# Grouped-query attention with four rotary jobs in flight and the transposes ahead of the scores

## The chip, the cores and the metric

One core of one Trainium2 chip runs the whole kernel. The metric is the device time of one execution in microseconds (us); the lower, the better.

## The reference

The input is two sequences of 512 tokens with 256 features (1024 tokens in all, in fp32). Four stages follow each other, each of the form `x = x + f(layernorm(x))`: a latent attention with 16 heads, the block "ffn", a small multi-head attention, and the block "ffn" again with the same weights. The change touches only the first half of "ffn", so it runs twice:

```python
h = _rmsnorm(hidden_states, ln1_w)
q = _rope((h @ Wq).reshape(B, S, 32, 128))
k = _rope((h @ Wk).reshape(B, S, 4, 128))
v = (h @ Wv).reshape(B, S, 4, 128)
k, v = repeat(k, 8), repeat(v, 8)          # 8 query heads share a key head
scores = einsum('bqhd,bkhd->bhqk', q, k) / sqrt(128), causal
o = einsum('bhqk,bkhd->bqhd', softmax(scores), v) @ Wo
x = resid + o
```

The second half of "ffn" is a mixture of 32 experts on the normalised `x`.

## The kernel before

Every product that must keep fp32 accuracy is made of three fp32r matmuls (`split_product`, L53 to L55): hi times hi, hi times lo, lo times hi, where "hi" is a rounded copy of a tile made by ScalarE (ACT) and "lo" is what is left, made by VectorE (DVE) or GpSimd (POOL).

`gqa_phase` is the attention of "ffn". In the profile its tiles are called `f0g_...` in the first "ffn" and `f1g_...` in the second. Its order of work is written out by hand for each engine, with counting semaphores between the engines. It has two parts.

**The start.** The list `GQA_START` orders 11 rotary jobs (8 for keys "k", 3 for queries "q"), 8 value projections "v", the second half of the norm "n", and the four score tiles "s" of unit 0. A rotary job n takes this way: TensorE (PE) projects into a PSUM bank (`rotate_pe`), DVE multiplies by the cosines (`rotate_cos`, L1112), ACT copies the two halves crosswise (`rotate_swap`, L1119 and L1120), POOL multiplies by the sines (`rotate_sin`, L1125), DVE adds (`rotate_full`, L1131), ACT makes "hi" (`rotate_hi`, L1138), and DVE or POOL makes "lo" (`rotate_lo`, L1143). The two temporaries of a job come from `temps`, which has 3 slots (`GQA_SLOTS`); a job's swap waits for the "lo" of the job three before it. ACT takes `rotate_hi` of a job right after the swap of the next one. In the same stage ACT and POOL also split the eight 128-column parts of Wq (`wq_hi_split` L1180, `wq_lo_split` L1185), one behind each rotary job. ACT begins the phase with two weight splits and only then takes the square root for the norm (`norm.root`, L965).

**The units.** 64 units U follow (4 key heads, 2 sequences, 8 query heads), each of four query tiles t of 128 rows. In the loop body of U, PE does for each t: the causal scores of unit U+1 (three fp32r products and one bf16 product with the mask, L258), then the transposes of the normalised probabilities of unit U (`turn`, L293, t+1 of them). With t = 0 it also projects the query of unit U+3 (tile `X`), with t = 1 and 3 it multiplies unit U-1's probabilities with the values (tile `O`), and with t = 1 and 2 it multiplies unit U-2's result with Wo (tiles `acc`):

```python
for t in range(QT):
    if U + 1 < GQA_UNITS:
        scores(pe, U + 1, t)
    a.turn(pe, U, U % 2, t)
```

The other engines follow it. DVE takes for each t the row maximum of U+1 (L263), the lo part of the transposed tile (L313) and the reciprocal of the row sums (L279). With t = 0 it also has `take_lo` of U-2 (L1285, it frees `O` for the next product with the values), `rotate_lo` of the query of U+2 (L1143) and `rotate_cos` of the query of U+3; with t = 3 it has `rotate_full`. ACT takes the hi part (L307) and the exponentials (L273), POOL the normalisation (L286), the sines, and for the first 8 units the residual (L980). Every 8 units the two `acc` banks are added to `y` by DVE (`flush`, L1275): bank 0 at t = 3 of the unit after the last product, bank 1 at t = 1 of the next. Both wait until all four tiles of the last product are done. The next group's first product waits for the two flushes. Wo comes through four buffers `wo_raw` in rows 2 and 3 of the scratch tile `spare`; a load is issued when the fourth one before it is split.

Between the start and unit 0, PE waits for the "lo" of the last two rotary jobs.

## Time and profile before

| | us |
|---|---|
| median of 3 runs | 2689.75 (2689.74 to 2690.07) |
| the profiled execution | 2690.82, its span 2689.0 |
| first "ffn" attention, norm to last flush | 515 to 1124 |
| of it the start, up to the first scores of unit 1 | 515 to 577.7 |
| second "ffn" attention | 1755 to 2364 |
| PE busy, whole span | 91% |
| DVE, ACT, POOL busy, whole span | 69%, 56%, 49% |

A time is the position in the span in us. A row of the timeline gives the start, the length, the engine, the line, the operation and the tiles that it writes and reads; "[9.13 <-DVE ...]" says that the engine stood idle for 9.13 us before it, and what released it. A row of busy times gives the stretch, its length, then the busy us and the number of instructions of PE, PEld (weight loads), DVE, ACT and POOL, then PE's granted clock as a share of full speed, the DMA share and GB/s. Matmul ends are modelled and longer than the pace at which matmuls follow each other, so a short pause of PE shows only in the distance between two starts.

### The profile page before, as it was taken

What the parts mean: (1) busy time and instruction counts of PE and PEld (TensorE: products, weight loads), DVE (VectorE), ACT (ScalarE), POOL (GpSimd) and SP (SyncE); (2) the same over time, 40 slices, a digit from 0 to 9 for tenths busy, and PEclk for the clock granted to TensorE, in tenths of its full rate; (3) what the DMA queues carried; (4) which work ended last, traced back from release to release, by engine and by line L of the source; (5) the groups of instructions that cost most, each with busy time, mean ns of one, the idle gap of its engine ahead of it and who ended that gap; (6) DMA issues with size and microseconds to landing.
All of it is one profiled execution on the core that took longest, in us unless ns stands there. A gap on an engine that the chain in (4) does not pass through costs nothing. (4 is left out here: it accounts for less than half of the span.)

```text
span 2689.0 us, 48739 instructions
## 1 busy us (share of the span) xinstructions
PE 2459.6 (91%) x14504; PEld 2058.0 (77%) x14504; DVE 1846.8 (69%) x3953; ACT 1511.9 (56%) x3729; POOL 1323.0 (49%) x1362
## 2 busy tenths in 40 slices
PE   5899999779999999789996999969999999969998
PEld 2788888658888888678885676757888888858887
DVE  5788888667777777645555565667777777745555
ACT  2566666467777777433332454556777777623333
POOL 1566666367757575223333333447756666503332
PEclk7899999889999999889998798979999999979999
DMA  1000000100101000023331000011000000013332
GB/s 35 14 9 12 10 9 11 41 14 23 30 3 31 3 15 1 13 92 109 109 109 46 1 1 1 0 41 30 21 15 19 15 17 2 1 58 109 109 109 84
DMA packets 100587, 92.46 MB, mean 34 GB/s; under 512 B 12050, under 2 KB 90178, under 8 KB 100420
## 3 DMA queue, kind: packets, MB, share of 16 engines
q1 hardware_dynamic: 100420, 90.45, 10.8%
q8 instruction: 79, 1.29, 0.2%
q14 instruction: 88, 0.72, 0.1%
HBM read 89.09 MB, written 1.32 MB: 34 GB/s over the span
## 5 line engine op out<-in xcount | busy, mean ns | idle before, releaser
L286 POOL TENSOR_TENSOR f0g_prob<-f0g_prob,f0g_rinv 128x128 f32<-128x128 f32 (+3 forms) x256 | 212.4, 830 | 172.0 <-DVE f0g_rinv L279 171.8
L286 POOL TENSOR_TENSOR f1g_prob<-f1g_prob,f1g_rinv 128x128 f32<-128x128 f32 (+3 forms) x256 | 212.4, 830 | 171.6 <-DVE f1g_rinv L279 171.5
L273 ACT ACTIVATE f0g_prob<-f0g_S,f0g_negmax 128x128 f32<-128x128 f32 (+3 forms) x256 | 136.1, 532 | 120.9 <-DVE f0g_negmax L263 119.2
L273 ACT ACTIVATE f1g_prob<-f1g_S,f1g_negmax 128x128 f32<-128x128 f32 (+3 forms) x256 | 136.1, 532 | 120.8 <-DVE f1g_negmax L263 119.1
L1728 POOL TENSOR_TENSOR f0e_scaled<-f0e_gate,f0e_weight 128x512 f32<-128x512 f32 x66 | 85.4, 1293 | 240.3 <-ACT f0e_gate L1715 237.4
L1728 POOL TENSOR_TENSOR f1e_scaled<-f1e_gate,f1e_weight 128x512 f32<-128x512 f32 x66 | 85.4, 1294 | 239.6 <-ACT f1e_gate L1715 236.7
L286 POOL TENSOR_TENSOR a_prob<-a_prob,a_rinv 128x512 f32<-128x512 f32 x128 | 133.3, 1041 | 132.0 <-DVE a_rinv L279 129.1
L313 DVE TENSOR_TENSOR f0g_pt_lo<-f0g_T,f0g_pt_hi 128x128 fp32r<-128x128 f32 (+3 forms) x256 | 123.2, 482 | 68.8 <-ACT f0g_pt_hi L307 68.8
L313 DVE TENSOR_TENSOR f1g_pt_lo<-f1g_T,f1g_pt_hi 128x128 fp32r<-128x128 f32 (+3 forms) x256 | 123.3, 482 | 68.1 <-ACT f1g_pt_hi L307 68.0
L286 POOL TENSOR_TENSOR b_prob<-b_prob,b_rinv 128x128 f32<-128x128 f32 (+3 forms) x128 | 91.9, 720 | 135.9 <-DVE b_rinv L279 135.7
L263 DVE TENSOR_REDUCE f1g_negmax<-f1g_S 128x1 f32<-128x128 f32 (+3 forms) x256 | 121.9, 476 | 5.2 <-PE f1g_S L258 5.2
L263 DVE TENSOR_REDUCE f0g_negmax<-f0g_S 128x1 f32<-128x128 f32 (+3 forms) x256 | 121.9, 476 | 5.0 <-PE f0g_S L258 4.9
L307 ACT CAST f0g_pt_hi<-f0g_T 128x128 fp32r<-128x128 f32 (+3 forms) x256 | 110.0, 430 | 26.1 <-PE f0g_T L293 23.4
L307 ACT CAST f1g_pt_hi<-f1g_T 128x128 fp32r<-128x128 f32 (+3 forms) x256 | 109.9, 430 | 25.6 <-PE f1g_T L293 23.0
L1721 ACT CAST f0e_a_hi<-f0e_inner 128x512 fp32r<-128x512 f32 x66 | 41.0, 621 | 142.8 <-DVE f0e_inner L1736 142.8
L1721 ACT CAST f1e_a_hi<-f1e_inner 128x512 fp32r<-128x512 f32 x66 | 41.0, 621 | 142.8 <-DVE f1e_inner L1736 142.8
L293 PE MATMUL f0g_T<-ident_sb,f0g_prob 128*128 128x128 f32 x640 | 113.9, 276 | 0.1
L307 ACT CAST b_pt_hi<-b_T 128x128 fp32r<-128x128 f32 (+3 forms) x128 | 54.6, 427 | 105.7 <-PE b_T L293 105.3
L293 PE MATMUL f1g_T<-ident_sb,f1g_prob 128*128 128x128 f32 x640 | 113.6, 275 | 0.1
L1131 DVE TENSOR_TENSOR hT<-hT 128x512 f32<-128x512 f32 x138 | 102.0, 739 | 12.9 <-POOL hT L1125 12.9
L1125 POOL TENSOR_TENSOR hT<-hT,f1g_sin 128x512 f32<-128x512 f32 x69 | 89.9, 1303 | 27.9 <-ACT hT L1120 27.7
L1125 POOL TENSOR_TENSOR hT<-hT,f0g_sin 128x512 f32<-128x512 f32 x69 | 89.9, 1303 | 27.8 <-ACT hT L1120 27.7
(495 smaller groups left out, 9704.4 us busy)
## 6 DMA issues: line engine op xcount, KB each, us to landing
f0e_weight<-w_table SPq DMA_DIRECT2D x33, 512.0 KB, 3.6
f1e_weight<-w_table SPq DMA_DIRECT2D x33, 512.0 KB, 3.7
hT<-in_L_ffn_Wo SPq DMA_DIRECT2D x64, 128.0 KB, 2.1
f0g_wq_raw<-in_L_ffn_Wq SPq DMA_DIRECT2D x32, 128.0 KB, 2.2
f0m_raw<-in_L_ffn_Wg SPq DMA_DIRECT2D x32, 128.0 KB, 2.1
f0m_raw<-in_L_ffn_Wu SPq DMA_DIRECT2D x32, 128.0 KB, 2.2
f0m_raw<-in_L_ffn_Wd SPq DMA_DIRECT2D x32, 128.0 KB, 2.2
f1g_wq_raw<-in_L_ffn_Wq SPq DMA_DIRECT2D x32, 128.0 KB, 2.2
```

What stands on the lines that cost most here:

```text
L263: dve.tensor_reduce(self.negmax[:, 4 * par + t:4 * par + t + 1], self.S[t % 2][:, 0:self.used(t)], AX_X, ALU.max, negate=True).then_inc(se ...
L273: act.activation(self.prob_part(par, t, 0, self.used(t)), self.S[t % 2][:, 0:self.used(t)], ACT.Exp, bias=bias[:, n], accum_out=self.rowsu ...
L286: pool.tensor_tensor(part, part, self.rinv[:, n].broadcast_to([P, w]), ALU.mult).then_inc(self.normed.sem, 1)
L293: ins = pe.transpose(self.T[t % 2][:, kt * P:(kt + 1) * P], self.prob_part(par, t, kt * P, (kt + 1) * P), self.c.ident[:, :])
L307: act.copy(dst, src).then_inc(self.pt_hi_done.sem, 1)
L313: dve.tensor_tensor(dst, src, hi.bitcast(F32), ALU.subtract).then_inc(self.pt_lo_done.sem, 1)
L1125: pool.tensor_tensor(temp(n)[1], temp(n)[1], sin[:, :], ALU.mult).then_inc(sin_done.sem, 1)
L1131: dve.tensor_tensor(temp(n)[1], temp(n)[0], temp(n)[1], ALU.add).then_inc(full_done.sem, 1)
L1721: act.copy(a_hi[half][:, :], inner[half][:, :]).then_inc(a_hi_done.sem, 1)
L1728: pool.tensor_tensor(scaled[half][:, :], gate[half][:, :], weight[slot][:, half * 512:half * 512 + 512], ALU.mult).then_inc(weighed.sem, 1)
```

## The change

Four things change in `gqa_phase`, and nothing in what is computed.

1. The start has four slots instead of three (the fourth uses rows of `y`, free until the residual is written). ACT's `rotate_hi` and the "lo" parts follow one job later, and DVE takes the sum of the previous job ahead of the "lo". The splits of Wq parts 5, 6 and 7 move out of the start into units 0, 1 and 2. ACT takes the square root of the norm first. Before unit 0 PE waits only for the last job that had the fourth slot (job 7); POOL waits for job 10 before its first unit.
2. In the units DVE's `rotate_lo` moves from t = 0 to t = 2, and the flush of bank 0 from t = 3 to t = 2. The query jobs of the units alternate between two temporaries, so that a swap waits for the job two before it.
3. `out_done` counts twice a unit, after tiles 0 and 1 and after tiles 2 and 3, and each flush waits only for its own bank. Wo has two buffers instead of four.
4. PE takes the transposes of unit U ahead of the scores of unit U+1.

```diff
-GQA_SLOTS = 3
+GQA_SLOTS = 4
-        wo_raw = [spare[:, 2 + n // 2, n % 2 * HID:(n % 2 + 1) * HID] for n in range(4)]
+        wo_raw = [spare[:, 3, n * HID:(n + 1) * HID] for n in range(2)]
+        rows = y[:, 0:QT, :].rearrange("p t h -> p (t h)")
         temps = [(spare[:, 0, :], spare[:, 1, :]), (spare[:, 2, :], spare[:, 3, :]),
-                 (a.prob[1][:, 0:SEQ], a.prob[1][:, SEQ:2 * SEQ])]
+                 (rows[:, 0:SEQ], rows[:, SEQ:2 * SEQ]), (a.prob[1][:, 0:SEQ], a.prob[1][:, SEQ:2 * SEQ])]
-        def temp(n):
-            return temps[n % GQA_SLOTS if n < N_START else 0]
+        def temp(n):
+            if n < N_START:
+                return temps[n % GQA_SLOTS]
+            return spare[:, 0, :], spare[:, 1 + (n - N_START) % 2, :]
+        def last_in(slot):
+            return max(n for n in range(N_START) if n % GQA_SLOTS == slot)
...
         def load_wo(sp, n):
-            sp.wait_ge(wo_lo_done.sem, wo_lo_done.at(n - 3))
+            sp.wait_ge(wo_lo_done.sem, wo_lo_done.at(n - 1))
...
         def split_at(U):
+            if g == 0 and u < 3:
+                wq.append(5 + u)
...
-            if tiles[-1] == QT - 1:
-                ins.then_inc(out_done.sem, 1)
+                if t % 2 == 1:
+                    ins.then_inc(out_done.sem, 1)
         def flush(dve, g, b, n):
-            dve.wait_ge(out_done.sem, out_done.at(GQA_PER * g + GQA_REP * (b + 1)))
+            dve.wait_ge(out_done.sem, out_done.at(2 * (GQA_PER * g + GQA_REP * (b + 1)) - 1 + n))
...
-                for n in range(N_START - 2, N_START):
-                    wait_low(pe, n)
+                wait_low(pe, last_in(3))
                 for U in range(GQA_UNITS):
                     for t in range(QT):
+                        a.turn(pe, U, U % 2, t)
                         if U + 1 < GQA_UNITS:
                             scores(pe, U + 1, t)
-                        a.turn(pe, U, U % 2, t)
...
+                norm.root(act, 0)
                 wk_hi_split(act, 0)
                 wq_hi_split(act, 0)
-                norm.root(act, 0)
                 wv_hi_split(act)
-                wq_hi_split(act, 1)
                 norm.hi(act, 0)
                 norm.root(act, 1)
+                wq_hi_split(act, 1)
...
                         rotate_swap(act, job)
-                        if rotated:
-                            rotate_hi(act, rotated[-1])
+                        if len(rotated) >= 2:
+                            rotate_hi(act, rotated[-2])
                         rotated.append(job)
-                        if len(rotated) in range(3, 8):
+                        if len(rotated) in range(3, 5):
                             wq_hi_split(act, len(rotated))
...
                         rotate_cos(dve, job)
-                        if len(rotated) >= 2 and not on_pool(len(rotated) - 2):
-                            rotate_lo(dve, rotated[-2])
                         if rotated:
                             rotate_full(dve, rotated[-1])
+                        if len(rotated) >= 3 and not on_pool(len(rotated) - 3):
+                            rotate_lo(dve, rotated[-3])
...
-                        if t == 0:
-                            if U >= 1 and ahead(U - 1):
-                                rotate_lo(dve, made(U - 1))
-                            if ahead(U):
-                                rotate_cos(dve, made(U))
+                        if t == 0 and ahead(U):
+                            rotate_cos(dve, made(U))
...
-                        if t == 3:
-                            if ahead(U):
-                                rotate_full(dve, made(U))
+                        if t == 2:
+                            if U >= 1 and ahead(U - 1):
+                                rotate_lo(dve, made(U - 1))
                             if u == GQA_REP + 1:
                                 flush(dve, g, 0, 0)
                             if u == 1 and g >= 1:
                                 flush(dve, g - 1, 1, 0)
+                        if t == 3 and ahead(U):
+                            rotate_full(dve, made(U))
...
                         rotate_sin(pool, job)
-                        n = len(rotated) - 1
+                        n = len(rotated) - 3
...
-                        if len(rotated) in range(1, 7):
+                        if len(rotated) in range(1, 4):
                             wq_lo_split(pool, len(rotated) + 1)
...
+                wait_low(pool, last_in(2))
```

## Rows read from the trace of the kernel before

**Rows 1.** Busy time of each engine by stage, first attention
```profile
515.00:577.70 62.70, 34.54 (x146) 26.71 (x147) 42.77 (x83) 35.99 (x68) 36.05 (x31) 0.80 0.15 44
...
586.00:1103.00 517.00, 502.20 (x3399) 433.94 (x3400) 405.51 (x991) 379.32 (x1031) 335.66 (x370) 1.00 0.05 14
```

**Rows 2.** Timeline of PE: first matmul of units 0, 1, 10, 11, 12, 62
```profile
577.70 0.55 PE L53 MATMUL f0g_S<-f0g_k_hi,f0g_q_hi 128*128 128x256 f32 x1 [9.13 <-DVE f0g_k_lo L1143]
...
586.09 0.36 PE L53 MATMUL f0g_S<-f0g_k_hi,f0g_q_hi 128*128 128x256 f32 x1 [0.89 <-ACT f0g_prob L273]
...
661.85 0.28 PE L53 MATMUL f0g_S<-f0g_k_hi,f0g_q_hi 128*128 128x256 f32 x1
...
672.16 0.28 PE L53 MATMUL f0g_S<-f0g_k_hi,f0g_q_hi 128*128 128x256 f32 x1
...
680.23 0.28 PE L53 MATMUL f0g_S<-f0g_k_hi,f0g_q_hi 128*128 128x256 f32 x1
...
1102.99 0.28 PE L53 MATMUL f0g_S<-f0g_k_hi,f0g_q_hi 128*128 128x256 f32 x1
```

**Rows 3.** Timeline of PE inside units 5, 10 and 11
```profile
622.36 0.39 PE L293 MATMUL f0g_T<-ident_sb,f0g_prob 128*128 128x128 f32 x2
622.76 0.50 PE L53 MATMUL f0g_O<-f0g_pt_hi,f0g_v_hi 128*128 128x512 f32 x1
...
665.19 0.50 PE L53 MATMUL f0g_O<-f0g_pt_hi,f0g_v_hi 128*128 128x512 f32 x1 [0.59 <-DVE f0g_o_lo L1285]
...
668.93 0.36 PE L53 MATMUL f0g_acc<-f0g_wo_hi,f0g_o_hi 128*128 128x256 f32 x1 [1.13 <-DVE f_y L1275]
...
674.44 0.23 PE L258 MATMUL f0g_S<-f0g_mask,f0g_eye 128*128 128x128 bf16 x1
674.50 0.39 PE L293 MATMUL f0g_T<-ident_sb,f0g_prob 128*128 128x128 f32 x2
674.65 0.47 PE L53 MATMUL f0g_O<-f0g_pt_hi,f0g_v_hi 128*128 128x512 f32 x1
```

**Rows 4.** Timeline of PE, start and unit 0: what follows mask and transposes
```profile
554.48 0.23 PE L258 MATMUL f0g_S<-f0g_mask,f0g_eye 128*128 128x128 bf16 x1
554.51 0.49 PE L53 MATMUL f0g_acc<-hT_hi,f0g_pt_hi 128*128 128x512 f32 x1
554.84 0.40 PE L54 MATMUL f0g_acc<-hT_hi,f0g_pt_lo 128*128 128x512 f32 x1
...
583.72 0.50 PE L53 MATMUL f0g_S<-f0g_k_hi,f0g_q_hi 128*128 128x512 f32 x1
584.05 0.39 PE L54 MATMUL f0g_S<-f0g_k_hi,f0g_q_lo 128*128 128x512 f32 x1
```

**Rows 5.** Timeline of DVE in unit 5
```profile
623.14 0.93 DVE L1143 TENSOR_TENSOR f0g_q_lo<-hT,f0g_q_hi 128x512 fp32r<-128x512 f32 x1 [0.17 <-ACT f0g_q_hi L1138]
...
627.33 0.56 DVE L313 TENSOR_TENSOR f0g_pt_lo<-f0g_T,f0g_pt_hi 128x384 fp32r<-128x384 f32 x1 [1.09 <-ACT f0g_pt_hi L307]
...
627.99 0.67 DVE L263 TENSOR_REDUCE f0g_negmax<-f0g_S 128x1 f32<-128x512 f32 x1
```

**Rows 6.** Busy time of the rotary jobs' stage
```profile
531.00:577.70 46.70, 29.25 (x131) 22.44 (x131) 30.88 (x47) 29.83 (x57) 29.70 (x26) 0.90 0.03 9
```

**Rows 7.** Timelines of ACT and DVE in the start
```profile
520.03 1.28 ACT L965 ACT_TABLE_LOAD   x1
...
521.57 0.20 DVE L970 RECIPROCAL f0gn_rstd<-f0gn_sd 128x8 f32<-128x8 f32 x1 [3.39 <-ACT f0gn_sd L965]
...
543.24 0.68 DVE L1112 TENSOR_TENSOR hT<-f0g_acc,f0g_cos 128x512 f32<-128x512 f32 x1
...
547.64 0.68 DVE L1112 TENSOR_TENSOR f0g_prob<-f0g_acc,f0g_cos 128x512 f32<-128x512 f32 x1
...
550.20 1.75 DVE L1131 TENSOR_TENSOR hT<-hT 128x512 f32<-128x512 f32 x1 [1.88 <-POOL hT L1125]
```

**Rows 8.** Waits between 531 and 577 us: waited in total, times, longest
```profile
POOL f0g_wq_lo L1185 <- ACT f0g_wq_hi L1180: 9.4, 5, 2.2
```

More of the change, by code:

```diff
@@ L1110, in rotate_cos @@
             dve.wait_ge(projected.sem, projected.at(n + 1))
-            dve.wait_ge(full_done.sem, full_done.at(before(n) + 1))
+            had = n - GQA_SLOTS if n < N_START else last_in(0) if n == N_START else n - 1
+            dve.wait_ge(full_done.sem, full_done.at(had + 1))
             dve.tensor_tensor(temp(n)[0], bank(n)[:, :], cos[:, :], ALU.mult).then_inc(cos_done.sem, 1)
@@ L1116, in rotate_swap @@
             act.wait_ge(cos_done.sem, cos_done.at(n + 1))
-            if before(n) >= 0:
-                wait_low(act, before(n))
+            if n == N_START + 1:
+                act.wait_ge(full_done.sem, full_done.at(last_in(1) + 1))
+            elif n >= GQA_SLOTS:
+                wait_low(act, n - GQA_SLOTS if n < N_START else last_in(0) if n == N_START else n - 2)
             act.copy(temp(n)[1][0:64, :], bank(n)[64:128, :])
@@ L1279, in take_hi @@
             act.wait_ge(a.pv_done.sem, a.pv_done.at(U + 1))
-            act.wait_ge(out_done.sem, out_done.at(U - 1))
+            act.wait_ge(out_done.sem, out_done.at(2 * (U - 1)))
             act.copy(o_hi[U % 2][:, :], a.O[:, :]).then_inc(a.o_hi_done.sem, 1)
@@ L1372, in _ @@
                         rotate_swap(act, job)
-                        if rotated:
-                            rotate_hi(act, rotated[-1])
+                        if len(rotated) >= 2:
+                            rotate_hi(act, rotated[-2])
                         rotated.append(job)
-                        if len(rotated) in range(3, 8):
+                        if len(rotated) in range(3, 5):
                             wq_hi_split(act, len(rotated))
-                rotate_hi(act, rotated[-1])
+                for job in rotated[-2:]:
+                    rotate_hi(act, job)
                 for U in range(GQA_UNITS):
@@ L1481, in _ @@
                         rotated.append(job)
-                        if len(rotated) in range(1, 7):
+                        if len(rotated) in range(1, 4):
                             wq_lo_split(pool, len(rotated) + 1)
-                n = len(rotated) - 1
-                if on_pool(n):
-                    rotate_lo(pool, rotated[n])
+                for n in range(N_START - 3, N_START):
+                    if on_pool(n):
+                        rotate_lo(pool, rotated[n])
+                wait_low(pool, last_in(2))
                 for U in range(GQA_UNITS):
```

19 lines of the change are left out of this document (8 added, 11 removed).

## The prediction, made before the changed kernel was run

> **What bounds the kernel now.** I read the busy times by stage first, to see which part of the attention has slack. From 586 to 1103 us PE is busy for 502.2 of 517.0 us at the full clock (2.4 GHz level), while DVE has 405.5, ACT 379.3 and POOL 335.7 [rows 1]. In the 62.7 us of the start no engine is full: DVE 42.8, ACT 36.0, POOL 36.1, PE 34.5 at a mean granted clock of 0.80 [rows 1]. So the start is bound by latency between engines, and the units by PE, almost.
>
> "Almost" needs the distances of starts. Unit 11 takes 680.23 - 672.16 = 8.07 us and unit 10 takes 672.16 - 661.85 = 10.31 us [rows 2]. From unit 1 to unit 62 it is 1102.99 - 586.09 = 516.9 us for 61 units, 8.47 us each [rows 2]. I take 8.09 as a unit of PE alone (unit 11 has no pause in it). 61 of these are 493.5 us, so PE stands for 23.4 us in this stretch. Inside the units there are two places. In unit 5 the product with the values starts 0.40 us after the transposes (622.36 to 622.76), in unit 11 only 0.15 us (674.50 to 674.65): 0.25 us go in waiting for `take_lo`, which frees the bank `O` [rows 3]. In a flush unit the same wait leaves PE idle for 0.59 us, and one for the flush of bank 1 for 1.13 us more [rows 3]; 10.31 - 8.09 = 2.2 us in each of 7 such units, 15.5 us, and about 8 us in the 54 others.
>
> Why is `take_lo` late when DVE is busy for 78% only? The timeline of DVE in unit 5 shows a chain that has no PE in it: `rotate_lo` (0.93 us, after 0.17 us of waiting for ACT) stands ahead of `rotate_cos` and the maximum of t = 1; ACT's exponential and swap come behind these, and ACT's next hi part behind the swap, so that DVE stands for 1.09 us at t = 2, and the maximum of t = 3 begins late, at 627.99 [rows 5]. The next `take_lo` hangs on it.
>
> **The start, part by part.** (a) ACT takes the norm's square root first. Before, its table load began at 520.03, behind two splits that wait for DMA, and DVE stood for 3.39 us until the reciprocal at 521.57 [rows 7]. The load (1.28 us) now falls into the time before the moments are ready, so DVE's norm can go on some 3 us earlier. What is late next is Wv's split, which waits for its DMA and is ahead of `norm.hi` on ACT. By the work between, about 2.0 us are left; the bounds are 0 (all given back at DMA or at the moments of the second half, which are still behind the first apply) and 3.39.
>
> (b) Four slots, `rotate_hi` one job later, and three of the Wq splits gone. From 531 to 577.7 us (46.7 us) the busiest engine, DVE, has 30.9 us of work, ACT 29.8, POOL 29.7 and PE 29.3 [rows 6], so 15.8 us is the most that better overlap can give. The beat in the middle is 547.64 - 543.24 = 4.40 us for one rotary job and one value projection [rows 7], against 3 to 3.5 DVE operations of about 0.6 to 0.7 us. In it POOL waits 9.4 us in five pieces for ACT's Wq hi parts, which stand behind a `rotate_hi` that waits for POOL's own sines [rows 8]: a ring through three engines, opened by the later `rotate_hi` and by the splits that move. What stays is a sum of DVE that meets a "lo" on POOL (1.75 us in place of 0.69 [rows 7]), and four softmax tiles that pass ACT, DVE and POOL one after the other. I take a little under half of the 15.8: 7 us; bounds 0 and 15.8. In it is the gate: PE waited 9.13 us for job 10 [rows 2] and now waits for job 7, but it is not 9.13 us of gain, as ACT and DVE reach unit 0 only after their own jobs 8 to 10, and POOL waits for job 10 too.
>
> (c) Unit 0 took 8.39 us without any product with values or Wo [rows 2], partly at the lower clock (1.2 GHz level): its first score matmul is 0.55 us long, that of unit 10, of the same shape, 0.28 [rows 2]. With a shorter idle ahead of it and the projection of its query early I take 1.4 us less; bounds 0 and 2. The moved Wq splits add one ACT and one POOL operation to units 0 to 2, where POOL, busy for 65% of the units [rows 1], has room; without it they would cost at most about 1 us a unit, my estimate from a quarter of the 4.40 us beat in which each has its place now.
>
> Start: 2.0 + 7 + 1.4 = 10.4 us less per attention.
>
> **The units, part by part.** (d) `rotate_lo` at t = 2. It leaves the chain ahead of `rotate_cos` with its wait, 0.93 + 0.17 = 1.1 us, and goes into the 1.09 us in which DVE stood [rows 5]. ACT's swap and hi part come about 1 us earlier. But the "lo" (0.7 to 0.93 us) now stands ahead of the maximum of t = 3, so the ring gets shorter by the 0.17 us and a little of overlap only, some 0.2 to 0.3 us: from the 8.34 us that it sets today (8.09 + 0.25) to about 8.1. With PE at 8.33 (below) that is enough for `take_lo` to be in time, with less than 0.5 us to spare.
>
> Here a shared resource counts: in the start a DVE sum with both inputs in SBUF took 1.75 us beside a POOL operation [rows 7], and the moved "lo" is of the same kind and now meets POOL's normalisation. By the same stretch, up to 0.8 us, the reserve is gone: this is rival 2. The Trainium skill, "SBUF — State Buffer", section "Who interferes with whom", says that a DVE operation with two SBUF inputs and a reading GpSimd operation exclude each other for a whole instruction; the 1.75 us row agrees.
>
> (e) Flushes. Bank 0 is flushed a tile earlier and each bank waits only for its half of the last product. At t = 1 of unit 10 DVE arrives about 1 us earlier (d), so the wait of 1.13 us falls to little. I leave 0.3 us a flush unit, 2 us in all; bound 7 x 2.2.
>
> (f) Transposes first. PE issues the same instructions, but what follows what changes. A matmul that follows transposes starts its successor late: the score matmul at 583.72 has 0.33 us to the next where 0.23 is the pace of 512 columns [rows 4]. That is paid once for each t before and after. The bf16 mask matmul was followed by transposes, 0.06 us later [rows 3], with nothing to see behind it. Now the mask is followed by an fp32r matmul of `X`, `acc` or `O`. The start shows that order: 0.03 us, and then 0.33 us in place of 0.23 [rows 4]. So 0.03 + 0.33 - 0.23 - 0.06 = 0.07 us more at each t; I take 0.06, since each start is read to 0.01 us, 0.24 us a unit. PE's own unit becomes 8.09 + 0.24 = 8.33 us. For 61 units this costs 14.6 us; bounds 0 and 17. The gain of the order, that hi parts and scores become ready together, is in the ring of (d). It also puts every score behind a wait for POOL's normalised tile, which is asked for a whole loop body after its scores, with POOL busy for 65% [rows 1].
>
> The Trainium skill, "TensorE: Matmul & The Clock Gate", section "Step-by-step: what each phase is for", says that weight loads are pulled ahead of matmuls in flight and so hide; by it the exchange would be free and a unit would stay at 8.09 us (rival 3). Rows 4 show 0.1 us that is not hidden.
>
> (g) Two Wo buffers: a load may start when the part two before is split, a unit or two ahead of its use, 8 us or more for 128 KB. SP's queue holds the next Wq load behind it, again with a unit to spare. I cost it at nothing; if a load came late, ACT would stop in front of every later tile.
>
> (h) End. The last flush of bank 0 no longer waits for tiles 2 and 3 (six matmuls of 256 columns, 0.12 us each at half the 0.23 us pace of 512 [rows 4]): 0.6 us less, bounds 0 and 0.7.
>
> Units: 23.4 us of pauses go to 2, minus 14.6 us of (f): 7 us less per attention. Sum: 10.4 + 7 + 0.6 = 18 us, twice, 36 us. The profiled execution took 2690.8 us, so 2654.8; the median is 1.07 us below it, so 2653.7, and I say 2654.
>
> **Rivals.**
> 1. The forecast above: 2654, its own range 2644 to 2664. Chance 0.50.
> 2. PE's pauses do not vanish, they move. The "lo" in front of the maximum of t = 3 meets POOL, `take_lo` is late again, and 0.12 us a unit stay on top of 8.33: the units give nothing net, 8.45 against 8.47. For it: the same amount of DVE work in the ring. Against it: the 1.09 us hole [rows 5]. Only start and end count, 22 us: 2668. Chance 0.20.
> 3. The exchange costs PE nothing: 8.09 us a unit, 14.6 us more twice: 2625. Against it: rows 4. Chance 0.08.
> 4. The four slots do little: the order of jobs in each engine's queue and the softmax tiles set the beat, and (b) gives 0 to 1 us. Then 11.5 us twice: 2667. The edit would not do what it is made for. Chance 0.15.
> 5. Slower. PE's scores now queue behind the wait for POOL's normalised tile. If that tile came after PE asks for it, the ring scores, maximum, exponential, normalisation, transpose would close over a unit. It decides when POOL falls behind by what a loop body leaves between its tile and PE's use of it; then a unit takes as long as POOL and its waits. The start's gain of 10.4 + 0.6 us is used up at 8.47 + 0.18 = 8.65 us a unit, and at 8.7 us the attention is 3 us longer: 2696. POOL's 335.7 us of 517 [rows 1] speak against it. Chance 0.04.
> The remaining 0.03 are partial cancellations that end at no change.
>
> **Numbers.** The range 2632 to 2674 takes in rivals 1, 2 and 4 with the bounds of (a) and (c), and leaves out most of rival 3 and rival 5. What this measurement can tell from no change is 0.2%, 5.4 us. Faster: 0.93; same: 0.03; slower: 0.04.
>
> **What would show it.** The distance of two units' first matmuls is 8.3 us nearly everywhere, with no 10.3 left and no idle for `O`; 8.09 would show rival 3, 8.45 with waits for `O` rival 2. Behind the mask matmul the next fp32r matmul keeps 0.31 to 0.33 us. Unit 0 begins about 9 us earlier, near 568 to 569 us, with a pause ahead of it much below 9.13 us. The rotary beat is near 3 us. The prediction fails if the exchange of transposes and scores brings a wait that I did not see, or if the start's order of tiles eats the slots.

## The result, and the profile after

The changed kernel takes 2655.86 us (median of 4 runs, 2655.18 to 2659.24), the kernel before 2689.74 us on the same chip (2688.32 to 2690.07). The ratio is 0.9878 with a 95% interval of 0.986 to 0.9895: 33.9 us less (1.2%), where 36 were forecast. The profiled execution took 2655.34 us with a span of 2653.6, 35.5 us less than the profiled one before.

First the positions of a few instructions, taken from the timelines: the first `bn_stats` of the norm, the first score matmuls of units 1, 2 and 63 (they are issued in the loop bodies 0, 1 and 62, which "unit" means here), and the end of the last flush. In us, first attention / second:

| | norm to unit 0 | unit 0 | units 1 to 61 | unit 62 to the end | sum |
|---|---|---|---|---|---|
| before | 61.60 / 62.20 | 8.39 / 7.75 | 516.90 / 517.13 | 21.24 / 21.20 | 608.13 / 608.28 |
| after | 55.08 / 55.17 | 8.60 / 8.33 | 507.62 / 507.29 | 20.92 / 20.92 | 592.22 / 591.71 |
| difference | -6.5 / -7.0 | +0.2 / +0.6 | -9.3 / -9.8 | -0.3 / -0.3 | -15.9 / -16.6 |

The two attentions give 32.5 us. The other 3 us between the two profiled spans lie in code that the change does not touch: the first attention alone began at 514.04 us here and at 516.10 before, and in the runs below at anything between 513.9 and 518.3.

Second, the busy times by stage, in the columns of [rows 1]; the last three rows cut the pause ahead of unit 0 and its first half:

```profile
515.00:570.00 55.00, 36.17 (x152) 27.94 (x152) 42.56 (x79) 33.66 (x66) 32.23 (x27) 0.82 0.17 50
...
586.00:1103.00 517.00, 512.17 (x3454) 449.82 (x3453) 395.53 (x994) 389.08 (x1037) 343.66 (x369) 1.00 0.05 15
```
```profile
561.00:569.00 8.00, 0.00 (x1) 0.03 (x1) 6.15 (x10) 5.37 (x11) 5.78 (x6) 0.68 0.00 0
569.00:571.00 2.00, 2.00 (x8) 1.71 (x9) 2.00 (x3) 0.78 (x2) 2.00 (x2) 0.50 0.00 0
571.00:573.00 2.00, 2.00 (x8) 1.51 (x6) 1.86 (x3) 0.30 (x2) 0.92 (x1) 0.50 0.00 0
```

In the units PE is now busy for 512 of 517 us, ten more than in [rows 1]: its pauses are gone. In the start DVE has nearly the same work, 42.6 us after 42.8, in a window cut 7.7 us shorter. But PE still stands idle for 8 us ahead of unit 0, and then works for 4 us at half the clock (0.50, the 1.2 GHz level). The clock had been 0.68 in the mean of the pause. The timeline of PE says the same; it shows the first matmul of unit 0, then the first score matmuls of units 0, 1, 9, 10, 11 and 62 (compare [rows 2]):

```profile
569.00 0.45 PE L293 MATMUL f0g_T<-ident_sb,f0g_prob 128*128 128x128 f32 x1 [8.03 <-issue]
569.12 0.55 PE L53 MATMUL f0g_S<-f0g_k_hi,f0g_q_hi 128*128 128x256 f32 x1
...
577.72 0.35 PE L53 MATMUL f0g_S<-f0g_k_hi,f0g_q_hi 128*128 128x256 f32 x1
...
643.89 0.36 PE L53 MATMUL f0g_S<-f0g_k_hi,f0g_q_hi 128*128 128x256 f32 x1
...
652.18 0.36 PE L53 MATMUL f0g_S<-f0g_k_hi,f0g_q_hi 128*128 128x256 f32 x1
...
660.83 0.36 PE L53 MATMUL f0g_S<-f0g_k_hi,f0g_q_hi 128*128 128x256 f32 x1
...
1085.34 0.36 PE L53 MATMUL f0g_S<-f0g_k_hi,f0g_q_hi 128*128 128x256 f32 x1
```

Unit 9 takes 8.29 us (643.89 to 652.18), as nearly all others; the flush unit 10 takes 8.65, where it took 10.31. Inside the units, PE again (compare [rows 3, 4]):

```profile
657.16 0.23 PE L258 MATMUL f0g_S<-f0g_mask,f0g_eye 128*128 128x128 bf16 x1
657.51 0.36 PE L53 MATMUL f0g_acc<-f0g_wo_hi,f0g_o_hi 128*128 128x256 f32 x1
...
661.27 0.23 PE L258 MATMUL f0g_S<-f0g_mask,f0g_eye 128*128 128x128 bf16 x1
661.30 0.48 PE L53 MATMUL f0g_X<-hT_hi,f0g_wq_hi 128*128 128x512 f32 x1
```

Behind a mask matmul the next product starts 0.03 us later (661.27 to 661.30), as [rows 4] had it; in the flush unit it starts 0.35 us later (657.16 to 657.51), and this is the only pause that is left in it. The timeline of DVE in unit 5 (compare [rows 5]):

```profile
624.22 0.56 DVE L263 TENSOR_REDUCE f0g_negmax<-f0g_S 128x1 f32<-128x384 f32 x1 [1.17 <-PE f0g_S L258]
...
625.60 0.67 DVE L1150 TENSOR_TENSOR f0g_q_lo<-hT,f0g_q_hi 128x512 fp32r<-128x512 f32 x1
626.19 0.69 DVE L263 TENSOR_REDUCE f0g_negmax<-f0g_S 128x1 f32<-128x512 f32 x1
```

The same "lo" over all units, from 586 to 1103 us (line, engine, operation, tiles, count, busy us, mean ns, idle us before it):

```profile
L1150 DVE TENSOR_TENSOR f0g_q_lo<-hT,f0g_q_hi 128x512 fp32r<-128x512 f32 x60 | 40.8, 680 | 0.0
```

Before, the same group had 61 operations of 850 ns and 12.8 us of idle time ahead of them. The moved "lo" now takes 0.67 us without a wait, and DVE's idle time of 1.17 us is now one for PE's scores: PE sets the pace, DVE has slack. In the start (compare [rows 7]) the square root's table load is over before the moments are there, and the reciprocal waits 0.28 us in place of 3.39. The rows are ACT's, then DVE's in the norm and at the gate (what PE waits for ahead of unit 0), then POOL's at the gate:

```profile
513.89 1.28 ACT L965 ACT_TABLE_LOAD   x1 [7.17 <-PEq L682]
```
```profile
516.40 0.20 DVE L970 RECIPROCAL f0gn_rstd<-f0gn_sd 128x8 f32<-128x8 f32 x1 [0.28 <-ACT f0gn_sd L965]
...
569.26 1.52 DVE L1150 TENSOR_TENSOR f0g_k_lo<-hT,f0g_k_hi 128x512 fp32r<-128x512 f32 x1
570.70 1.76 DVE L1150 TENSOR_TENSOR f0g_k_lo<-f_y,f0g_k_hi 128x512 fp32r<-128x512 f32 x1
572.39 0.28 DVE L263 TENSOR_REDUCE f0g_negmax<-f0g_S 128x1 f32<-128x128 f32 x1
```
```profile
566.30 1.27 POOL L1132 TENSOR_TENSOR f_y<-f_y,f0g_sin 128x512 f32<-128x512 f32 x1 [0.98 <-ACT f_y L1127]
567.52 1.27 POOL L1150 TENSOR_TENSOR f0g_k_lo<-f0g_prob,f0g_k_hi 128x512 fp32r<-128x512 f32 x1
568.74 1.49 POOL L286 TENSOR_TENSOR f0g_prob<-f0g_prob,f0g_rinv 128x512 f32<-128x512 f32 x1
570.19 1.72 POOL L1150 TENSOR_TENSOR f0g_k_lo<-hT,f0g_k_hi 128x512 fp32r<-128x512 f32 x1
```

PE's gate is the "lo" of job 7, POOL's at 567.52 (out of the slot in `f0g_prob`). It stands in POOL's queue behind the sines of job 10, so the gate opens only when the sines of the last job are done, though PE no longer waits for that job. Behind it DVE's "lo" of two jobs take 1.52 and 1.76 us: each starts while POOL is in an operation (568.74 and 570.19), and the maximum that unit 1 needs comes at 572.39. The first of them ends at 570.78, 0.55 us behind the end of that POOL operation (570.23), as if it had waited for it.

### The profile page after: what moved, and what is told of

Same layout as the page of the kernel before. It is cut to its first block and busy times, and to the rows that moved or that the text cites. A ratio compares the mean times of both kernels' runs of the same rounds, so it can differ in the third digit from the quotient of the medians.

```text
span 2653.6 us, 48737 instructions
## 1 busy us (share of the span) xinstructions
PE 2458.5 (93%) x14504; PEld 2071.4 (78%) x14504; DVE 1829.8 (69%) x3953; ACT 1525.3 (57%) x3729; POOL 1342.5 (51%) x1362
## 5 line engine op out<-in xcount | busy, mean ns | idle before, releaser
L286 POOL TENSOR_TENSOR f0g_prob<-f0g_prob,f0g_rinv 128x128 f32<-128x128 f32 (+3 forms) x256 | 230.2, 899 | 147.9 <-DVE f0g_rinv L279 147.8
L286 POOL TENSOR_TENSOR f1g_prob<-f1g_prob,f1g_rinv 128x128 f32<-128x128 f32 (+3 forms) x256 | 230.3, 900 | 147.3 <-DVE f1g_rinv L279 147.2
L53 PE MATMUL f0g_S<-f0g_k_hi,f0g_q_hi 128*128 128x256 f32 (+2 forms) x256 | 104.0, 406 | 3.2 <-ACT f0g_prob L273 2.8
L53 PE MATMUL f1g_S<-f1g_k_hi,f1g_q_hi 128*128 128x256 f32 (+2 forms) x256 | 103.8, 405 | 3.2 <-ACT f1g_prob L273 2.8
L307 ACT CAST a_pt_hi<-a_T 128x512 fp32r<-128x512 f32 x128 | 74.5, 583 | 50.7 <-PE a_T L293 50.7
```

The costliest lines, as they stand in the source:

```text
L53: pe.matmul(out, w[0], x[0], start=start, stop=False, skip_group_check=True)
L286: pool.tensor_tensor(part, part, self.rinv[:, n].broadcast_to([P, w]), ALU.mult).then_inc(self.normed.sem, 1)
L307: act.copy(dst, src).then_inc(self.pt_hi_done.sem, 1)
```

## The experiments

The theory to be tested was the forecast's: the start and the units gain apart from each other; in the units the moved "lo" and the flush edits remove the pauses, and the exchange of transposes and scores gives a part of it back. The rival on the exchange was that it costs nothing or even carries the gain; in the start, that the slots do nothing. Each run gives the table's pieces.

| | median, us | ratio to before, interval | norm to unit 0 | units 1 to 61 | last part |
|---|---|---|---|---|---|
| only the start's edits | 2676.24 | 0.9944, 0.9927 to 0.9961 | 54.66 / 54.69 | 517.35 / 517.58 | 21.22 |
| only the units' edits | 2670.59 | 0.9927, 0.991 to 0.9943 | 63.03 / 60.59 | 507.60 / 507.31 | 20.9 |
| scores first | 2633.64 | 0.9785, 0.9768 to 0.9801 | 55.08 / 54.58 | 496.28 / 495.94 | 20.62 |
| "lo" back at t = 0 | 2679.56 | 0.9958, 0.9944 to 0.9972 | 55.15 / 54.95 | 518.96 / 519.23 | 20.9 |
| old flushes | 2658.04 | 0.9876, 0.9859 to 0.9892 | 54.90 / 54.79 | 507.73 / 507.32 | 21.5 |
| square root late | 2657.44 | 0.9874, 0.9858 to 0.9891 | 57.85 / 56.99 | 507.61 / 507.24 | 20.9 |
| three slots | 2658.97 | 0.9886, 0.9869 to 0.9902 | 56.57 / 56.12 | 507.60 / 507.21 | 20.9 |
| scores first, gate earlier | 2635.64 | 0.9792, 0.9776 to 0.9808 | 52.85 / 52.88 | 497.13 / 496.69 | 20.6 |
| no mask | 2619.35 | 0.9744, 0.9729 to 0.9759 | 55.09 / 55.00 | 488.37 / 488.19 | 20.86 |
| scores first, no mask | 2615.62 | 0.9727, 0.9712 to 0.9742 | 54.02 / 54.65 | 488.12 / 488.12 | 20.5 |
| Wq splits in the start | 2663.06 | 0.9899, 0.9884 to 0.9914 | 57.90 / 57.64 | 507.61 / 507.22 | 20.9 |
| scores first, flush ahead | 2629.00 | 0.9769, 0.9756 to 0.9782 | 54.00 / 53.52 | 493.63 / 493.61 | 20.6 |

**The start alone, and the units alone.** In the first the loop bodies of the units are as before and the flushes too (the two Wo buffers and the second temporary stay), in the second the start is (slots, `rotate_hi`, Wq splits, ACT's order). The diffs, against the changed kernel, show the core:

```diff
-                        if t == 2:
-                            if U >= 1 and ahead(U - 1):
-                                rotate_lo(dve, made(U - 1))
...
-                        a.turn(pe, U, U % 2, t)
                         if U + 1 < GQA_UNITS:
                             scores(pe, U + 1, t)
+                        a.turn(pe, U, U % 2, t)
```
```diff
-GQA_SLOTS = 4
+GQA_SLOTS = 3
...
-            if g == 0 and u < 3:
-                wq.append(5 + u)
...
+                norm.root(act, 0)
                 wv_hi_split(act)
```

> The changed start with the units as before: PE takes the scores first, the lo part of the query at t = 0, the flush of bank 0 at t = 3, and each flush waits for all four tiles. Theory A, that start and units gain side by side (6.4 us and 9.5 us per attention in the two profiles): 2690 - 2 x 6.4 = 2677, unit distances 8.36, 10.3 in flush units. Rival, that the start's gain is given back when the units' own ring is slower: near 2685.

> The start as before (three slots, hi parts one job behind, all Wq splits in the start, the square root late, PE waits for jobs 9 and 10), the units changed. Theory A: 2690 - 2 x 9.5 = 2671, unit distances 8.29 and 8.65 in flush units. Rival, that the units gain only through the shorter start: above 2680.

Measured 2676.24 (2674.52 to 2677.92) and 2670.59 (2668.16 to 2672.46). The gains are 13.9 and 19.5 us, 33.4 together against 33.9 for the whole on the medians: they add. The start's edits leave the units as they were (517.35 against 516.90), and the units' edits leave the start as it was; of it, the stretch from the first `rotate_cos` to unit 0 is 47.1 and 46.8 us, 46.7 before and 40.9 after.

**Scores first.** The exchange alone is undone.

```diff
                     for t in range(QT):
-                        a.turn(pe, U, U % 2, t)
                         if U + 1 < GQA_UNITS:
                             scores(pe, U + 1, t)
+                        a.turn(pe, U, U % 2, t)
```

> The changed kernel with only the order on PE undone: the scores of the next unit ahead of the transposes. Theory A, that the exchange costs PE 0.20 us a unit (mask followed by an fp32r matmul) and the other edits alone close the pauses: units of 8.09 us, 2656 - 2 x 61 x 0.2 = 2632. Rival B, that the exchange is what closes the pauses, because transposed tile and scores become ready together: waits for O come back, units of 8.3 us or more, 2656 to 2665.

Measured 2633.64 (2631.84 to 2636.49), and units of 8.09 us. So the exchange costs 11.3 us of units an attention, 22.2 us in all by the medians, and gives nothing back; this version beats both kernels. Its timeline of PE shows the mask matmul followed by transposes 0.06 us later, and 0.34 us from the first product to the second only behind the transposes; and in the flush unit the 0.60 us between the transposes of t = 2 and `acc`, where three transposes lead to 0.25 us elsewhere:

```profile
656.25 0.23 PE L258 MATMUL f0g_S<-f0g_mask,f0g_eye 128*128 128x128 bf16 x1
656.31 0.39 PE L293 MATMUL f0g_T<-ident_sb,f0g_prob 128*128 128x128 f32 x2
656.50 0.49 PE L53 MATMUL f0g_O<-f0g_pt_hi,f0g_v_hi 128*128 128x512 f32 x1
656.84 0.39 PE L54 MATMUL f0g_O<-f0g_pt_hi,f0g_v_lo 128*128 128x512 f32 x1
...
658.61 0.50 PE L293 MATMUL f0g_T<-ident_sb,f0g_prob 128*128 128x128 f32 x3
659.21 0.35 PE L53 MATMUL f0g_acc<-f0g_wo_hi,f0g_o_hi 128*128 128x256 f32 x1
```

**The moved "lo" undone.**

```diff
-                        if t == 2:
-                            if U >= 1 and ahead(U - 1):
-                                rotate_lo(dve, made(U - 1))
+                        if t == 0:
+                            if U >= 1 and ahead(U - 1):
+                                rotate_lo(dve, made(U - 1))
```

> The changed kernel with only the query's lo part back at t = 0 on VectorE, ahead of the cosines. Theory A, that this move opened the ring of VectorE and ScalarE: the waits for O come back, units of 8.4 us or more, +10 to +15 us: 2666 to 2671. Rival, that the place of the lo part does not matter once PE's own unit is 8.29 us: 2656.

Measured 2679.56 (2677.16 to 2681.25): the direction is right, the size was missed by 8 us or more. The units cost 11.3 and 11.9 us more, a little more than before the change. Of that, 10.0 and 10.7 us lie in the seven flush units of each attention. Ordinary units are nearly all 8.26 to 8.38 us, hardly longer than PE's own 8.29, but the flush units are back at 9.8 to 10.4, although bank 0 is flushed at t = 2 and each bank waits for its half only. PE in the flush unit, with the two waits of [rows 3] back:

```profile
656.59 0.50 PE L53 MATMUL f0g_O<-f0g_pt_hi,f0g_v_hi 128*128 128x512 f32 x1 [0.50 <-DVE f0g_o_lo L1294]
...
660.39 0.36 PE L53 MATMUL f0g_acc<-f0g_wo_hi,f0g_o_hi 128*128 128x256 f32 x1 [1.19 <-DVE f_y L1284]
```

The place of `rotate_lo` decides on the flush units too. What it decides with the scores first, where PE's own unit is 8.09 us, was not run.

**The flush edits undone.**

```diff
-            dve.wait_ge(out_done.sem, out_done.at(2 * (GQA_PER * g + GQA_REP * (b + 1)) - 1 + n))
+            dve.wait_ge(out_done.sem, out_done.at(2 * (GQA_PER * g + GQA_REP * (b + 1))))
...
                         if t == 2:
                             if U >= 1 and ahead(U - 1):
                                 rotate_lo(dve, made(U - 1))
-                            if u == GQA_REP + 1:
-                                flush(dve, g, 0, 0)
...
+                        if t == 3:
+                            if u == GQA_REP + 1:
+                                flush(dve, g, 0, 0)
```

> The changed kernel with only the flushes as before: bank 0 at t = 3, and both flushes wait for all four tiles. Theory A, from the run with the lo part at t = 0, whose flush units were back at 10.3 us: the move of the lo part is what lets the flush of bank 1 be early, the flush edits add little; flush units 8.7 to 9.3 us, 2656 to 2665. Rival, that the separate waits are what repaired the flush units: 10.3 us again, 2680.

Measured 2658.04 (2655.59 to 2659.42). The time lies in the expectation, the reading of it does not: the flush units stay at 8.65 us, below the 8.7 to 9.3 expected. What the edits give is the 0.6 us in the last part (21.51 against 20.92).

**The square root late.**

```diff
-                norm.root(act, 0)
                 wk_hi_split(act, 0)
                 wq_hi_split(act, 0)
+                norm.root(act, 0)
                 wv_hi_split(act)
+                wq_hi_split(act, 1)
                 norm.hi(act, 0)
                 norm.root(act, 1)
-                wq_hi_split(act, 1)
```

> The changed kernel with only ScalarE's order in the norm as before (two weight splits ahead of the square root). Theory A, that only 0.8 us of the 3.1 us by which VectorE's reciprocal is earlier reach the first rotary job, because VectorE's next operations meet GpSimd's splits: +1 to +2 us, 2657 to 2658. Rival, the predicted 2.0 us per attention: 2660.

Measured 2657.44 (2655.55 to 2664.86). Here too the table load stands late and DVE waits for it (ACT, then DVE):

```profile
522.44 1.28 ACT L965 ACT_TABLE_LOAD   x1
```
```profile
523.98 0.20 DVE L970 RECIPROCAL f0gn_rstd<-f0gn_sd 128x8 f32<-128x8 f32 x1 [3.75 <-ACT f0gn_sd L965]
```

From the first `bn_stats` to the first `rotate_cos` the attentions take 16.36 and 15.53 us, 14.11 and 14.33 in the changed kernel. This stretch hangs on weight DMAs and varies, so all profiles are better evidence: 15.34 us in the mean of the 6 attentions with the root late (13.8 to 16.4), 13.81 in that of the 22 with the root first (11.9 to 14.4). The order is worth 1.5 us there, and 0.6 more up to unit 0 (41.5 in place of 40.9 us from the first cos). Of the medians' difference, 1.6 us, nothing can be told at runs that spread over 4 to 9 us.

Why is it 1.5 us, when the reciprocal stands 3.1 us earlier in the changed kernel (2.36 us behind the first `bn_stats`, not 5.47)? In the first attention only 0.8 us of these reach the first cos. The two applies of the norm (L973) and the `TENSOR_SCALAR` between them (L958) take DVE 2.20, 3.21 and 2.30 us, where they took 1.38, 2.90 and 1.14: 2.3 us more, with POOL's splits beside them.

**Three slots.**

```diff
-GQA_SLOTS = 4
+GQA_SLOTS = 3
...
-                        if len(rotated) >= 2:
-                            rotate_hi(act, rotated[-2])
+                        if rotated:
+                            rotate_hi(act, rotated[-1])
```

> The changed kernel with three slots and hi and lo parts one job behind as before, PE waiting for the last two jobs, but the square root first and three Wq splits out of the start. Theory A, that slots and later hi parts carry most of the 5.7 us between first rotary job and unit 0: +3 to +5 us per attention, 2662 to 2666. Rival, that it is the Wq splits that leave the stage: 2656 to 2659.

Measured 2658.97 (2654.58 to 2661.54), as the rival had it. From the first cos to unit 0 it is 42.2 us in both attentions, 40.9 with four slots: 1.3 us, where the forecast had them in one term of 7 us with the Wq splits. The run also takes back the gate, so the 1.3 us are the sum of two parts. DVE's last `rotate_cos` (job 10), three slots first, then four:

```profile
563.97 0.69 DVE L1115 TENSOR_TENSOR hT<-f0g_acc,f0g_cos 128x512 f32<-128x512 f32 x1
```
```profile
564.33 0.69 DVE L1115 TENSOR_TENSOR f_y<-f0g_acc,f0g_cos 128x512 f32<-128x512 f32 x1
```

From the first cos to this one it is 35.2 us with three slots and 36.1 with four, so the slots and the later parts made the jobs' stretch 0.9 us longer. From here to the first scores of unit 0 (570.94 and 569.12) it is 7.0 us with three slots and 4.8 with four: the gain of 2.2 us is behind the last cos, where PE waits for fewer "lo". From the first cos to the first scores of unit 1 the two kernels differ by 0.4 us in the first attention and 1.6 in the second.

**The Wq splits back in the start.**

```diff
-            if g == 0 and u < 3:
-                wq.append(5 + u)
...
-                        if len(rotated) in range(3, 5):
+                        if len(rotated) in range(3, 8):
                             wq_hi_split(act, len(rotated))
...
-                        if len(rotated) in range(1, 4):
+                        if len(rotated) in range(1, 7):
                             wq_lo_split(pool, len(rotated) + 1)
```

> Changed kernel with the three splits of Wq blocks 5 to 7 back in the rotations ahead of the first attention unit, on ScalarE and GpSimd, as before; four buffers and the later q_hi stay. Theory A: these splits carried most of the 5.7 us that the rotations' stretch lost, since the fourth buffer and the later hi were worth only 0.6 to 1.05; so the stretch from the first cos to unit 0 comes back from 40.9 to 44 to 46 us, in both attentions, and the time is 2662 to 2666. Rival: each of the two groups of edits alone covers most of the gain (either alone unbinds the ring), so putting the splits back costs little, under 1.5 us an attention: 2656 to 2659.

Measured 2663.06 (2660.22 to 2664.02): the theory's time, and 43.70 us from the first cos to unit 0 in both attentions, just under its 44. So three splits are worth 2.8 us an attention. POOL's wait for them, as in [rows 8], first in this kernel from 530 to 574 us, then in the changed one from 528 to 570:

```profile
POOL f0g_wq_lo L1192 <- ACT f0g_wq_hi L1187: 8.6, 5, 3.3
```
```profile
POOL f0g_wq_lo L1192 <- ACT f0g_wq_hi L1187: 5.0, 2, 3.3
```

POOL stood for 9.4 us before, and for 8.6 us with the later `rotate_hi` and the fourth slot: these did not open the ring, fewer splits did. In this run 2.8 us more pass between the first and the last `rotate_cos`, and none behind it.

**The gate earlier, on top of scores first.** POOL takes the "lo" of job 7 ahead of the sines of job 10, DVE takes that of job 10 after the start, and POOL's wait for job 10 moves to its residual.

```diff
-                        rotate_sin(pool, job)
                         n = len(rotated) - 3
+                        last = len(rotated) == N_START - 1
+                        if last:
+                            rotate_lo(pool, rotated[n])
+                        rotate_sin(pool, job)
...
+                            if U == 0:
+                                rotate_lo(dve, rotated[N_START - 1])
```

> Scores ahead of the transposes again, and the end of the start shortened: the lo part of the last rotary job (10) goes on VectorE into t = 2 of unit 0, GpSimd waits for it only ahead of the first residual, and GpSimd makes the lo part of job 7 (PE's gate) ahead of the sines of job 10. Theory A, that the last lo parts stand on the path to unit 0 (1.76 us of VectorE, stretched by GpSimd, and about 1.3 us in the gate): 2 to 3 us less per attention than with the scores first alone (2634), 2628 to 2630. Rival, that the work only moves into unit 0: 2634.

Measured 2635.64 (2632.68 to 2638.54), not the theory's 2628 to 2630. PE's pause falls, as this row of its timeline says, and unit 0 begins 2 us earlier (38.9 us after the first cos, not 40.8), but unit 0 is 0.8 us longer (9.12 against 8.33) and units 1 to 61 another 0.8 us, so 0.1 to 0.6 us an attention is left.

```profile
569.28 0.55 PE L53 MATMUL f0g_S<-f0g_k_hi,f0g_q_hi 128*128 128x256 f32 x1 [6.23 <-issue]
```

That the work put off is done by the same engines in unit 0 is the likely reason; it was not tested by itself.

**Without the mask, in both orders.** What does the exchange cost, and why? Both kernels leave the causal mask out, and differ in the order only.

```diff
-                     (k_hi[...], k_lo[...]), (eye16[:, :], mask16[:, :]))
+                     (k_hi[...], k_lo[...]))
```

> The changed kernel without the four matmuls a unit that add the causal mask to the scores; the mask is left out of the computation (the scores above the diagonal are not masked). Theory A: the 0.20 us a unit that the exchange costs (8.29 against 8.09 with scores first) is a successor's price: an fp32r matmul is about 0.05 us longer when it stands behind the bf16 mask matmul or behind f32 transposes, and the changed order has two such places a tile, scores first has one. Without masks both orders have one (S behind T in the one, O or acc behind T in the other). So a stretch where PE never waits falls by 4 x (0.06 for the mask matmul itself + 0.05) to about 7.85 us a unit; where the ring of VectorE and ScalarE is longer than that, both orders stop at it together, between 7.85 and 8.1. Time 2655.9 - 122 x (0.2 to 0.44) = 2602 to 2632, and equal within 4 us to the run without masks and with scores first. Rival B: scores behind transposes cost in themselves (the bank, or the semaphore wait ahead of S); then this kernel stays 0.2 us a unit, 24 us in all, above the run without masks and with scores first.

> Changed kernel with the next unit's scores ahead of the transposes (as before), and without the mask matmuls (the causal mask is left out). Theory A: only the mask matmul's own 0.06 us a tile goes, since the transposes behind it were no dearer for it: 8.09 - 0.24 = 7.85 us a unit where PE never waits, or the ring's length if that is above; time 2633.6 - up to 29 = 2604 to 2632, within 4 us of the other order without masks. Rival B: the same here, but the other order stays 24 us above it.

Measured 2619.35 (2615.9 to 2623.88) and 2615.62 (2614.52 to 2617.29). The 61 units take 488.37 and 488.19 us in the one, 488.12 in the other: the 11.3 us between the orders are gone, theory A. Many of these units are 7.91 us, where the ring of the other engines may set the pace; but the two or three behind each flush unit are 7.77 to 7.80 us in both orders (with the mask these are 8.26 to 8.29 and 8.09), and there PE follows itself. The flush units are 8.9 us in both orders, longer than with the mask. The timelines of PE in such a unit, transposes first, then scores first:

```profile
671.47 0.60 PE L293 MATMUL f0g_T<-ident_sb,f0g_prob 128*128 128x128 f32 x4
671.83 0.47 PE L53 MATMUL f0g_S<-f0g_k_hi,f0g_q_hi 128*128 128x512 f32 x1
672.14 0.39 PE L54 MATMUL f0g_S<-f0g_k_hi,f0g_q_lo 128*128 128x512 f32 x1
672.36 0.39 PE L55 MATMUL f0g_S<-f0g_k_lo,f0g_q_hi 128*128 128x512 f32 x1
672.59 0.34 PE L53 MATMUL f0g_O<-f0g_pt_hi,f0g_v_hi 128*128 128x384 f32 x1
```
```profile
671.26 0.39 PE L55 MATMUL f0g_S<-f0g_k_lo,f0g_q_hi 128*128 128x512 f32 x1
671.50 0.60 PE L293 MATMUL f0g_T<-ident_sb,f0g_prob 128*128 128x128 f32 x4
671.85 0.42 PE L53 MATMUL f0g_O<-f0g_pt_hi,f0g_v_hi 128*128 128x384 f32 x1
672.11 0.34 PE L54 MATMUL f0g_O<-f0g_pt_hi,f0g_v_lo 128*128 128x384 f32 x1
```

In both, the product behind the transposes is paid once (0.31 us to its successor in place of 0.22 to 0.23, 0.26 in place of 0.18), and scores followed by `O` cost nothing (672.36 to 672.59). The mask is what makes the second place. A mask matmul costs (8.09 - 7.78) / 4 = 0.08 us where transposes follow it, and (8.29 - 7.78) / 4 = 0.13 us where an fp32r product does. Why the chip takes 0.05 us more there is not shown. The weight loads give one candidate. In the changed kernel, PEld and PE:

```profile
661.27 0.20 PEld L53 LDWEIGHTS f0g_X<-hT_hi,f0g_wq_hi 128*128 128x128 f32 x1
661.39 0.19 PEld L54 LDWEIGHTS f0g_X<-hT_hi,f0g_wq_lo 128*128 128x128 f32 x1
661.62 0.40 PE L54 MATMUL f0g_X<-hT_hi,f0g_wq_lo 128*128 128x512 f32 x1
```

The load for the product behind the mask begins 0.03 us ahead of its matmul (that of 661.30), the load for the next one 0.23 us ahead. A load that begins so late may be the price; no run changed the loads alone.

**Flush ahead of the reciprocal, on top of scores first.**

```diff
                         a.split_lo(dve, U, U % 2, t)
+                        if t == 1:
+                            if u == GQA_REP + 2:
+                                flush(dve, g, 0, 1)
+                            if u == 2 and g >= 1:
+                                flush(dve, g - 1, 1, 1)
                         if more:
                             a.invert(dve, U + 1, (U + 1) % 2, t)
```

> Scores first, and VectorE's addition of acc bank 1 to y (128x512, 0.69 us) put ahead of the reciprocal of tile 1 in place of behind it. In the run with scores first, the matmuls of acc at tile 2 of a flush unit wait 0.40 us for it (659.21 behind an addition that ran 658.38 to 659.07, while VectorE had waited 0.30 us for ScalarE's exp ahead of the reciprocal at 658.27). Theory A: the addition fills that wait and ends 0.4 to 0.5 us earlier, the 0.40 us goes from 7 units in each attention (8.49 to 8.1), and the time is 2633.6 - 5.6 = 2628, range 2627 to 2630. Rival B: the reciprocal is then 0.4 us late, GpSimd's product and the transposes of tile 1 a unit later with it, and PE waits there instead: flush units stay at 8.4 to 8.5, time 2632 to 2635.

Measured 2629.00 (2624.08 to 2629.85), theory A. The flush units are 8.16 us, not 8.49. PE, then DVE in unit 10:

```profile
656.92 0.50 PE L293 MATMUL f0g_T<-ident_sb,f0g_prob 128*128 128x128 f32 x3
657.17 0.36 PE L53 MATMUL f0g_acc<-f0g_wo_hi,f0g_o_hi 128*128 128x256 f32 x1
```
```profile
656.18 0.68 DVE L1284 TENSOR_TENSOR f_y<-f_y,f0g_acc 128x512 f32<-128x512 f32 x1
656.78 0.16 DVE L279 RECIPROCAL f0g_rinv<-f0g_rowsum 128x1 f32<-128x1 f32 x1
```

The reciprocal stands 0.2 us later than with scores first alone (2.91 us behind DVE's maximum of t = 0 at 653.87, not 2.70), the addition fills what was a wait, and `acc` follows the three transposes after 0.25 us. The 61 units lose 2.65 and 2.3 us, 5 us together, which is the difference of the medians within their spread. This is the best version found, 26.9 us below the changed kernel.

## Why the prediction came out as it did

The forecast of 2654 us is 1.9 us off, and the likeliest case was the one that came: pauses gone, PE at 8.3 us a unit. Its terms, an attention each, were less good than the sum: the start with unit 0 gave 6.3 and 6.4 us, where 10.4 were forecast, and the units gave 2.3 and 2.8 more than forecast. That these offset each other is luck, and so are 3 of the 35.5 us between the profiles, which lie outside the changed code. The place of unit 0, forecast at 568 to 569 us and found at 569.0, is luck too: measured from the start of the norm it moved by 6.5 us, not 9.

- **(a) Root first, 2.0 us:** 1.5 us up to the first cos, by the means over 28 attentions in all the profiles, and 0.6 behind it with the splits reordered. In the first attention 2.3 of the 3.1 us at the reciprocal went into DVE operations that ran beside POOL.
- **(b) The rotations' stretch, 7 us:** 5.75 us (46.66 to 40.91, first cos to unit 0). The cause was mis-sized more than the sum. Taken back one by one, the slots with the later hi part are worth 1.3 us, the Wq splits 2.8 and ACT's order 0.6, and 1.0 us is shared between them; it was not taken apart further. The step that failed is the overlap that the slots were to give: with them the stretch of the 11 jobs is 0.9 us longer, and their 1.3 us are a gate that opens 2.2 us sooner. The beat of jobs 3 to 7 is 2.9 us in the mean, near the 3 forecast (3.8 before), but the pair from which 4.40 was read now takes 4.84. Rival 4 was right on the slots, and wrong on the stretch.
- **(c) Unit 0, 1.4 us:** this step failed. Unit 0 is 0.2 and 0.6 us longer. The forecast had PE's pause much below 9.13 us; it is 8.03, since the gate's "lo" stands in POOL's queue behind the sines of job 10; the clock is down to 0.50 as before, and the first score matmul is 0.55 us long again.
- **(d) The moved "lo":** right in mechanism, and the largest gain. Without it the units are 11.3 to 11.9 us longer, nearly nine tenths of it in the flush units; in the others PE's own 8.29 us nearly covers the forecast's old ring of 8.34. Rival 2 fell: the mean "lo" went from 850 to 680 ns, and of waits for `take_lo` between 586 and 1079 us PE's timeline marks one (0.24 us). The forecast saw the "lo" beside POOL's normalisation as DVE's loss. It is POOL's: the "lo" of unit 5 starts at 625.60, POOL's product of 384 columns at 625.76, and that takes 1.20 us. In the units these products took 828 ns in the mean before and 1196 after; over all sizes the mean rose from 830 to 899 ns, and POOL has room. The Trainium skill, "SBUF — State Buffer", section "Who interferes with whom", says that DVE and GpSimd share a port pair under an exclusive lock, that a DVE instruction with two SBUF inputs contends with a GpSimd one that reads, and, of DVE's 2-port modes, that whoever issues first has the pair for the whole instruction; the trace agrees in these rows for an operation with two inputs, and at the gate, where POOL was first and DVE's "lo" took 1.52 and 1.76 us.
- **(e) Flush units, 0.3 us left over:** 0.36 (8.65 - 8.29). But the two flush edits add nothing to it. The gain is the "lo"'s, and most of what is left is the addition's place behind a reciprocal that waits for ACT, as moving it showed with scores first (8.49 to 8.16).
- **(f) The exchange, 0.24 us a unit, PE at 8.33:** 0.20 and 8.29, each t 0.05 in place of 0.06. Rival 3 fell. The Trainium skill, "TensorE: Matmul & The Clock Gate", section "Step-by-step: what each phase is for", has weight loads pulled ahead of matmuls in flight. By it alone both orders would take 8.09 us; the trace agrees where products follow each other (a load 0.23 us ahead of its matmul), and not behind the mask (0.03 us ahead), and the exchange cost 0.20 us a unit. The forecast held that the order had a use in the ring; none was found.
- **(g) Two Wo buffers, nothing:** the ordinary units are 8.26 to 8.29 us but for the first two and the last (7.7, 8.7, 7.8), and ACT waits for no DMA. One flush unit of the first attention is 9.0, with a wait of 0.47 us for the addition to `y`; the kernel before, with four buffers, has one 0.4 us longer than the rest in the second (10.68), so such a unit does not need the two buffers.
- **(h) End, 0.6 us:** 0.3. The separate waits give 0.6 us as forecast, and the exchange takes 0.3 back in this part (20.62 with scores first), which the term left out.
- **Units together, 7 us:** 9.3 and 9.8. Pauses of 23.4 us went to about 2 (507.62 - 61 x 8.29 = 1.9), and the exchange took 61 x 0.20 = 12.2 of the rest, where 14.6 were forecast.
- **Rival 5:** its wait did not come: from 586 to 1103 us PE waits for no tile of POOL's.

## What to carry to other kernels

Find the ring first. An engine at 97% with pauses at fixed places is held by a chain among the others, and moving one operation of 0.7 us past the chain's waits was worth 11 us an attention, more than all the buffers and split semaphores beside it. Most of it came back in 7 units of 61, those with the extra work, so look at them first. When PE is the bound, count what follows what: an order that only swapped neighbours took back 22 us of the 56 that the rest of the change brought. And take a change of many parts apart before keeping it: here the slots with the gate carried 1.3 us an attention and the flush edits 0.6.

## What the runs showed of the hardware

An fp32r product costs 0.05 us more behind the bf16 mask matmul than transposes do there, though the mask matmul itself is the same, four times a unit. ACT's table load ran at 513.89 us, ahead of the wait for the moments of its own operation (first used at 516.16); where it came late, the square root began 1.30 us after the load's start (522.44 to 523.74), so in this row the load costs its own 1.28 us and nothing behind it. A stretch by a neighbour: the same `TENSOR_SCALAR` of 128x4 took DVE 0.17 us at 515.76 and 2.30 us at 520.47, beside a subtraction of POOL from 520.40 that took 2.34 us.
